# A low-rank first attention built anew, and seven score banks in the quantised attention

## Chip, cores and metric

One core of a Trainium2 chip runs the whole program. Its engines are TensorE (PE; its weight loads are listed as PEld), VectorE (DVE), ScalarE (ACT), GpSimd (POOL) and SyncE (SP, which issues the DMAs). The metric is the device time of one execution in microseconds (us).

## What is computed

Four layers of attention, cross-attention and feed-forward, each with a residual and a layer norm, over 2048 tokens of width 256 (32 sequences of 64 tokens). Two of the twelve blocks matter here.

The first attention, 16 heads of width 128, causal within a sequence, where half of each head's query and key is of low rank and half is rotated by position:

```python
q_lat = x @ Wq_down                      # width 128
q_nope, q_pe = q_lat @ Wq_up, rope(q_lat @ Wq_rope)       # per head 64 + 64
kv_lat = x @ Wkv_down                    # width 64
k_nope, k_pe = kv_lat @ Wk_up, rope(x @ Wk_rope)
v = kv_lat @ Wv_up                       # per head 128
scores = [q_nope, q_pe] . [k_nope, k_pe] * scale, causal
out = softmax(scores) @ v @ Wo
```

The last cross-attention is quantised: 16 heads of width 16, every token sees all 2048 keys.

```python
attn = fq_unsigned(softmax(q_int . k_int))       # 8 bits by each row's maximum
out = (attn @ v_int) @ Wp + bp
```

## The kernel before

Work is tiled by 128 tokens (two sequences), so each block runs over 16 tiles; between blocks all engines meet at a barrier. Inside a block each engine has its own program, written by hand, and semaphores order them; nothing is rescheduled. PSUM has eight banks of 512 float32 columns, four in `core.lower` and four in `core.upper`.

**First attention** (`causal_attention` with `layer == 0`, names `l0a_...`). A turn of the loop does the front of tile f and the back of the tile before it. The front turns the input (L305), makes `q_lat` and `kv_lat` (L316, L318), raises them to all heads' queries, keys and values (L283; the rotated keys straight from the input, L277), rotates on DVE and adds on POOL (L437), and turns queries and keys head by head (L289). The back makes scores of 128 x 128 per head (L294) of which DVE takes the two 64 x 64 blocks that lie within a sequence and adds the mask (L483), finds the row maximum, and the exponentials, which come from Exp and Tanh on ACT head by head and five DVE passes (L499 to L509); then the probabilities are turned (L352), spread by DVE (L517), multiplied by v (L364) and by `Wo` over 16 heads (L377), and normalised (`Norm.dve`, L112). PE begins when all seven front weights have landed.

**Quantised attention** (`quantised_attention`, names `l3x_...`). Per head 2048 scores per row are made in two chunks of 1024 (L2326), which use three PSUM slots of two banks in turn. DVE takes the maximum of each chunk (L2432), then that of both (L2437) and a bias (L2441), ACT takes the exponentials of both chunks with their sums into 16-bit integers (L2385), and a DMA of SP turns each chunk (`dma_start_transpose`, L2314). Nine chunks later PE weighs the values with it (L2341). A chunk's scores wait until the exponentials three chunks back are done:

```python
if n >= SLOTS or prev:
    pe.wait_ge(exp_done, t * CHUNKS + n - SLOTS + 1)
```

The tile before is finished (output projection L2371, residual, norm) in the same steps. The loop of tiles holds three tiles in one pass, and the first tile and the end stand outside it.

Of the kernel before, what the change touches and what calls it, by code (L numbers as in the profile page):

```python
# [16 lines left out]
I16 = mybir.dt.int16  # L17
# [175 lines left out]
def causal_attention(core, layer):  # L193

# [16 lines left out]
    with Stage(core, name) as st:  # L211
# [47 lines left out]
        with nc.Block() as block:  # L259
# [205 lines left out]
            def _(dve):  # L465
# [79 lines left out]
                pipelined(dve, turn)  # L545

# [1468 lines left out]
def quantised_attention(core):  # L2015
# [12 lines left out]
    KC = 1024  # L2028
    CH = TOK // KC
    CT = KC // P  # L2030
    CHUNKS = H * CH
    SLOTS = 3
    BUFS = 16
    BY_DMA = (True,)
    TURN_LAG, PV_LAG = 5, 9
    TOTAL_STEP, RESUME, OT_STEP, Y_STEP, LAST_STEP = 6, 13, 14, 16, 19
    with Stage(core, "l3x") as st:
        wp, bp = st.sb("wp", [P, DC, D]), st.sb("bp", [P, D])
        qT, kT = st.sb("qT", [P, HP, TOK], BF16), st.sb("kT", [P, HP, TOK], BF16)
        v, v_int = st.sb("v", [P, KT, D]), st.sb("v_int", [P, KT, D], F16)  # L2040
# [3 lines left out]
        with ExitStack() as early:  # L2044
# [6 lines left out]
            qk = esb("qk", [P, 2, H, HD])  # L2051
# [168 lines left out]
        q_now = st.sb("q_now", [P, HP, P], BF16)  # L2220
        ps_now = st.sb("ps_now", [P, H])
        top2, top, bias = st.sb("top2", [P, H, CH]), st.sb("top", [P, H]), st.sb("bias", [P, H])
        total2, total, inv = st.sb("total2", [P, 3, H, CH]), st.sb("total", [P, H]), st.sb("inv", [P, H])
        e = st.sb("e", [P, BUFS, KC], I16)
        pT = st.sb("pT", [P, BUFS, CT, P], F16)
        o, oT, r = st.sb("o", [P, D]), st.sb("oT", [P, DC, P]), st.sb("r", [P, D])
        st6, mv, ve, rstd = st.sb("st6", [P, 6]), st.sb("mv", [P, 2]), st.sb("ve", [P, 1]), st.sb("rstd", [P, 1])
        (now_ready, s_made, bias_ready, exp_done, pT_made, pT_by_act, pT_by_dve, pv_made, o_taken, o_ready, oT_made, oT_ready,
         y_made, y_read, var_ready, rstd_ready) = st.signals(
            "now_ready s_made bias_ready exp_done pT_made pT_by_act pT_by_dve pv_made o_taken o_ready oT_made oT_ready "  # L2230
            "y_made y_read var_ready rstd_ready")
        pT_by_dma = st.signals(" ".join(f"pT_by_dma{b}" for b in range(BUFS)))

        slots = [lower[:, :KC], lower[:, KC:], upper[:, :KC]]
        shared = upper[:, 2 * BANK:3 * BANK]
        turn = shared.bitcast(BF16)
        oT_psum, y = shared[:, :D], shared[:, D:]
        out = upper[:, 3 * BANK:3 * BANK + D]


        def by_dma(n):
            return BY_DMA[n % len(BY_DMA)]

        TURNED = [n for n in range(CHUNKS) if not by_dma(n)]
        BY_DVE = TURNED[2::3]
        BY_ACT = [n for n in TURNED if n not in BY_DVE]

        def wait_copied(engine, t, n):

            if by_dma(n):  # L2250
                engine.wait_ge(pT_by_dma[n % BUFS], 16 * (t * (CHUNKS // BUFS) + n // BUFS + 1))
            elif n in BY_DVE:
                engine.wait_ge(pT_by_dve, t * len(BY_DVE) + BY_DVE.index(n) + 1)
            else:
                engine.wait_ge(pT_by_act, t * len(BY_ACT) + BY_ACT.index(n) + 1)

        def chunk_back(t, n, lag, new, prev):

            if n >= lag:
                return (t, n - lag) if new else None  # L2260
            return (t - 1, n - lag + CHUNKS) if prev else None

        def shared_uses(new, prev):

            uses = []
            for n in range(CHUNKS):
                at = chunk_back(0, n, TURN_LAG, new, prev)
                if at and not by_dma(at[1]):
                    uses.append(at)
                if prev and n in (OT_STEP, Y_STEP):  # L2270
                    uses.append((-1, "oT" if n == OT_STEP else "y"))
            return uses

        def wait_shared_free(engine, t, use, new, prev):

            uses = shared_uses(new, prev)
            at = uses.index(use)
            if at:
                back, who = uses[at - 1]
            elif TURNED and prev:  # L2280
                back, who = shared_uses(True, True)[-1]
                back -= 1
            else:
                return
            if who == "oT":
                engine.wait_ge(oT_ready, t + back + 1)
            elif who == "y":
                engine.wait_ge(y_read, t + back + 1)
            else:
                wait_copied(engine, t + back, who)  # L2290


        def tiles(engine, step):

            for n in range(CHUNKS):
                step(0, 0, n, True, False)
            with engine.Fori(0, TILES // 3) as i:
                for u in range(1, 4):
                    for n in range(CHUNKS):
                        step(3 * i + u, u % 3, n, True, True)  # L2300
            for n in range(LAST_STEP + 1):
                step(TILES, 1, n, False, True)

        def slot(third, n):
            return slots[(third * CHUNKS + n) % SLOTS]

        with nc.Block() as block:
            @block.sync
            def _(sp):
                for t in range(TILES):  # L2310
                    for n in range(CHUNKS):
                        if by_dma(n):
                            sp.wait_ge(exp_done, t * CHUNKS + n + 1)
                            sp.dma_start_transpose(pT[:, n % BUFS], e[:, n % BUFS].bitcast(F16)).then_inc(pT_by_dma[n % BUFS], 16)  # L2314

            @block.tensor
            def _(pe):
                def scores(t, third, n, prev):
                    h, i = n // CH, n % CH
                    rows = slice(h % 2 * ROWS, (h % 2 + 1) * ROWS)  # L2320
                    if n % (CHUNKS // 2) == 0:
                        pe.wait_ge(now_ready, 2 * t + n // (CHUNKS // 2) + 1)
                    if n >= SLOTS or prev:
                        pe.wait_ge(exp_done, t * CHUNKS + n - SLOTS + 1)
                    for b in range(KC // BANK):
                        last = nc.tensor.matmul(slot(third, n)[:, b * BANK:(b + 1) * BANK], q_now[rows, h // 2, :],  # L2326
                                                kT[rows, h // 2, i * KC + b * BANK:i * KC + (b + 1) * BANK],
                                                start=True, stop=True)
                    last.then_inc(s_made, 1)

                def turn_chunk(t, n):
                    for j in range(CT):
                        last = nc.tensor.transpose(turn[:, j * P:(j + 1) * P], e[:, n % BUFS, j * P:(j + 1) * P].bitcast(BF16),
                                                   core.ident_bf[:])
                    last.then_inc(pT_made, 1)

                def weigh_values(t, n):
                    h, i = n // CH, n % CH
                    wait_copied(pe, t, n)
                    for j in range(CT):  # L2340
                        last = nc.tensor.matmul(out[:, h * HD:(h + 1) * HD], pT[:, n % BUFS, j, :],  # L2341
                                                v_int[:, i * CT + j, h * HD:(h + 1) * HD],
                                                start=i == 0 and j == 0, stop=i == CH - 1 and j == CT - 1)
# [462 lines left out]
```

## Time and profile before

| | us |
|---|---|
| median of 3 runs (6356.16 to 6362.41) | 6359.33 |
| profiled execution, its own time | 6354.72 |
| its span in the trace | 6352.9 |
| first attention, within the span | 10.4 to 745 |
| quantised attention, loop of tiles | 4446 to 5618 |

PE is busy 75% of the span, DVE 57%, ACT 34%, POOL 13%. The shares are means over twelve blocks with different limits, so each of the two blocks has to be read alone, tile by tile or head by head. In the rows a float32 matmul stands as two MATMUL passes, so "x32" at L377 are sixteen matmuls, and a transpose by `ident` as one, so "x16" at L289 are sixteen; "128\*64 128x512" means 128 rows, 64 columns of weights, and 512 columns that move through.

### The profile page before, as it was taken

Reading aid. Unit: us, or ns where it says so; the run is one execution under the profiler, and the core shown is the slowest. Engines: PE = TensorE matmul, PEld = TensorE weight load, DVE = VectorE, ACT = ScalarE, POOL = GpSimd, SP = SyncE. Lnnn points to the kernel's source line nnn. Section 1 sums busy time; section 2 is a strip of 40 time slices with the busy share of each in tenths; the row PEclk is TensorE's granted clock in tenths of the full one; section 3 lists DMA queues with packets and bytes.
Section 4 is the critical chain, followed back from the end, with each engine's and each line's share of the span. In section 5 each row is a group of like instructions: output and inputs, shape, how many; then the busy total and the mean of one; then the engine's idle time right before and its main releaser. Section 6 shows DMA issues by size and latency. Waiting matters only on the chain. (4 is left out here: it accounts for less than half of the span.)

```text
span 6352.9 us, 70519 instructions
## 1 busy us (share of the span) xinstructions
PE 4739.2 (75%) x24587; PEld 2885.0 (45%) x24610; DVE 3625.7 (57%) x6167; ACT 2133.7 (34%) x3894; POOL 818.7 (13%) x810
## 2 busy tenths in 40 slices
PE   7888675459999996645699986765556566679998
PEld 4656453126666664433465554443112111135555
DVE  4555476756666665668556654457666666632222
ACT  3344354213232332232233331223555555531110
POOL 1111100013222221100222221000000000000000
PEclk9888787579999998867899998987555555569999
DMA  1000001010000000000100000000555565520000
GB/s 47 0 0 0 19 0 28 0 68 0 0 0 0 0 0 25 7 22 0 54 0 0 0 0 25 7 9 15 116 116 114 114 116 115 117 65 20 20 20 13
DMA packets 580155, 202.33 MB, mean 32 GB/s; under 512 B 546385, under 2 KB 571473, under 8 KB 576802
## 3 DMA queue, kind: packets, MB, share of 16 engines
q1 hardware_dynamic: 579970, 200.03, 13.9%
q8 instruction: 95, 1.56, 0.1%
q14 instruction: 90, 0.74, 0.0%
HBM read 63.64 MB, written 2.10 MB: 10 GB/s over the span
## 5 line engine op out<-in xcount | busy, mean ns | idle before, releaser
L2326 PE MATMUL psum<-l3x_kT,l3x_q_now 64*128 64x512 bf16 x1024 | 526.6, 617 | 429.6 <-ACT l3x_e L2385 414.1
L2432 DVE TENSOR_REDUCE l3x_top<-psum 128x1 f32<-128x1024 f32 x512 | 623.2, 1220 | 371.2 <-PE psum L2326 361.2
L2385 ACT ACTIVATE l3x_e<-psum,l3x_bias,l3x_ps_now 128x1024 int16<-128x1024 f32 x512 | 612.1, 1199 | 552.7 <-DVE l3x_bias L2441 552.7
L2341 PEld LDWEIGHTS psum<-l3x_v_int,l3x_pT 128*128 128x128 f16 x4096 | 144.8, 106 | 375.6 <-issue 370.4
L2326 PEld LDWEIGHTS psum<-l3x_kT,l3x_q_now 64*128 64x128 bf16 x1024 | 65.1, 106 | 529.2 <-ACT l3x_e L2385 497.9
L2670 DVE TENSOR_TENSOR l3f_h<-psum,l3f_sg 128x512 f32<-128x512 f32 x128 | 88.5, 692 | 351.3 <-PE psum L2563 351.0
L2603 ACT ACTIVATE l3f_sg<-psum 128x512 f32<-128x512 f32 x128 | 76.4, 597 | 562.0 <-PE psum L2563 562.0
L2563 PE MATMUL psum<-l3f_xT,l3f_gate_w 128*128 128x512 f32 x512 | 242.6, 596 | 2.5 <-DVE l3f_h L2670 1.8
L2563 PE MATMUL psum<-l3f_xT,l3f_up_w 128*128 128x512 f32 x512 | 241.1, 593 | 0.0
L2575 PE MATMUL psum<-l3f_down_w,l3f_h 128*128 128x256 f32 x1024 | 225.6, 379 | 0.0
L2575 PEld LDWEIGHTS psum<-l3f_down_w,l3f_h 128*128 128x128 f32 x1024 | 194.6, 190 | 38.4 <-issue 13.4
L1889 POOL TENSOR_TENSOR l1a_turning<-l1a_turning,l1a_by_sin 128x1024 f32<-128x1024 f32 x64 | 150.2, 2348 | 378.8 <-DVE l1a_by_sin L1926 378.8
L2341 PE MATMUL psum<-l3x_v_int,l3x_pT 128*128 128x16 f16 x4096 | 185.4, 177 | 4.8 <-DMA l3x_pT<-l3x_e 4.8
L277 PE MATMUL psum<-l2a_wv,l2a_xT 128*128 128x512 f32 x256 | 145.3, 732 | 57.4 <-DVE l2a_by_sin L477 57.4
L2563 PEld LDWEIGHTS psum<-l3f_xT,l3f_up_w 128*128 128x128 f32 x512 | 97.7, 191 | 123.3 <-issue 123.3
L1647 PE MATMUL psum<-l1a_wk,l1a_xT 128*128 128x512 f32 x256 | 139.5, 695 | 14.9 <-DVE l1a_by_sin L1926 14.9
L2563 PEld LDWEIGHTS psum<-l3f_xT,l3f_gate_w 128*128 128x128 f32 x512 | 97.6, 191 | 113.9 <-issue 109.9
L2658 DVE SCALAR_TENSOR_TENSOR l3f_acc<-psum,l3f_w_now,l3f_acc 128x256 f32<-128x256 f32 x128 | 62.0, 484 | 151.3 <-PE psum L2575 151.3
L112 DVE SCALAR_TENSOR_TENSOR l0a_ln_r<-X,psum 128x256 f32<-128x256 f32 x16 | 6.7, 421 | 229.1 <-PE psum L377 229.1
L2407 POOL COPY l3x_ps_now<-l3x_q_scale 128x8 f32 (+1 forms) x32 | 6.1, 189 | 1017.3 <-ACT l3x_e L2385 979.5
L1924 DVE TENSOR_TENSOR l1a_turning<-psum,l1a_cos 128x1024 f32<-128x1024 f32 x64 | 78.1, 1220 | 93.6 <-PE psum L1647 93.6
L412 ACT COPY l2a_v<-psum 128x1024 f32<-128x1024 f32 x32 | 32.4, 1013 | 282.2 <-PE psum L277 282.2
(608 smaller groups left out, 10822.7 us busy)
## 6 DMA issues: line engine op xcount, KB each, us to landing
l3x_pT<-l3x_e SPq DMA_TRANSPOSE x512, 2.8
l3f_gate_w<-in_l3f_gate SPq DMA_DIRECT2D x8, 512.0 KB, 3.7
l3f_up_w<-in_l3f_up SPq DMA_DIRECT2D x8, 512.0 KB, 4.6
l3f_down_w<-in_l3f_down SPq DMA_DIRECT2D x8, 512.0 KB, 5.7
X<-in_x SPq DMA_DIRECT2D x1, 2048.0 KB, 8.2
l0a_wo<-in_L_attn_Wo SPq DMA_DIRECT2D x1, 2048.0 KB, 13.5
l0s_ctxT<-in_ctxT SPq DMA_DIRECT2D x1, 2048.0 KB, 10.3
l0f_w<-in_l0f_w SPq DMA_DIRECT2D x1, 2048.0 KB, 16.9
```

Of the source, the lines that this page charges most:

```text
L277: last = nc.tensor.matmul(out[:, n * BANK:(n + 1) * BANK], xT[:, c, :], w[:, c, at + n * BANK:at + (n + 1) * BANK], start=c == 0, stop=c = ...
L1647: last = nc.tensor.matmul(out[:, n * BANK:(n + 1) * BANK], side[:, c, :], w[:, c, at:at + BANK], start=c == 0, stop=c == DC - 1)
L1889: nc.gpsimd.tensor_tensor(x[:], x[:], by_sin[g][:], ALU.add).then_inc(ready, 1)
L1924: nc.vector.tensor_tensor(x[:], src, cos_b, ALU.mult)
L2326: last = nc.tensor.matmul(slot(third, n)[:, b * BANK:(b + 1) * BANK], q_now[rows, h // 2, :], kT[rows, h // 2, i * KC + b * BANK:i * KC + ...
L2341: last = nc.tensor.matmul(out[:, h * HD:(h + 1) * HD], pT[:, n % BUFS, j, :], v_int[:, i * CT + j, h * HD:(h + 1) * HD], start=i == 0 and ...
L2385: nc.scalar.activation(e[:, n % BUFS, :], slot(third, n), ACT.Exp, bias=bias[:, h:h + 1], scale=ps_now[:, h:h + 1], accum_out=total2[:, th ...
L2432: nc.vector.tensor_reduce(top2[:, n // CH, n % CH:n % CH + 1], slot(third, n), X_AXIS, ALU.max)
L2563: last = nc.tensor.matmul(lower[:, at + half * BANK:at + (half + 1) * BANK], ws[:, c, ic * P:(ic + 1) * P], xT[:, c, g * GN:(g + 1) * GN], ...
L2575: last = nc.tensor.matmul(upper[:, n % 4 * BANK:n % 4 * BANK + D], h[:, u % 2, ic, tt * P:(tt + 1) * P], down_w[i][:, ic, :], start=ic == ...
L2603: nc.scalar.activation(sg[:, n % 2, :], lower[:, n % 2 * 2 * BANK:n % 2 * 2 * BANK + BANK], ACT.Silu).then_inc(sg_ready, 1)
L2670: nc.vector.tensor_tensor(h[:, u % 2, ic, :], lower[:, n % 2 * 2 * BANK + BANK:n % 2 * 2 * BANK + 2 * BANK], sg[:, n % 2, :], ALU.mult).th ...
```

## The change

**First attention.** `latent_attention` takes the place of `causal_attention` for layer 0. The up-projections of queries and keys are multiplied once at the start (`absorbed`, 16 matmuls), so per tile the query's latent part is 8 matmuls and the key's latent part is `kv_lat` itself; likewise `Wv_up` and `Wo` are multiplied once (`value_out`), so values are `kv_lat` turned back (`kv_rows`) and the output needs 8 matmuls. Scores are made only within a sequence: 32 matmuls of 64 x 64, whose results for the two sequences lie in PSUM's lower and upper 64 partitions. The causal mask is put into PSUM first by two identity matmuls 512 wide, and the scores are added to it there. Exp and Tanh take all heads in one instruction. Three tiles are under way at once, and the loads are waited for one by one.

**Quantised attention.** A head's 2048 scores lie in a pair of banks, a third bank and a single bank; pair and third exist twice, the single once, which makes seven banks. Maxima are taken in the order pair, third, single, exponentials in the order single, pair, third. One DMA turns the whole head. Values are weighed per head, in steps set by `PV_STEP`; sums are made in halves of a tile; POOL brings the query rows in a buffer twice as large. The loop of tiles holds one tile in a pass.

```diff
 def causal_attention(core, layer):
+    if layer == 0:
+        return latent_attention(core)
...
+                def turn(i, parity, at):
+                    if has(at, -1):
+                        pe.wait_ge(p_ready, i)
...
+                        for n in range(NP):
+                            last = nc.tensor.transpose(area_a[:, n * P:(n + 1) * P], flat(s[:, 2 * n:2 * n + 2, :]), core.ident[:])
+                        last.then_inc(pT_made, 1)
+                    if has(at, 0):
...
+                        for b in range(2):
+                            nc.tensor.matmul(per_head(area_c[:, b * BANK:(b + 1) * BANK], NP), core.ident[:],
+                                             over_heads(mask[:], NP), start=True, stop=False)
+                        for h in range(H):
+                            for seq in HALVES:
+                                last = nc.tensor.matmul(area_c[seq, h * SEQ:(h + 1) * SEQ], qT[:, h % 2, h // 2, seq],
+                                                        kT[:, h % 2, h // 2, seq], start=False, stop=h % NP == NP - 1)
+                        last.then_inc(s_made, 1)
...
+                    if has(at, 0):
+                        dve.wait_ge(s_made, i + 1)
+                        nc.vector.tensor_reduce(top[:], per_head(area_c, H), X_AXIS, ALU.max)
+                        dve.drain()
+                        nc.vector.tensor_tensor(s[:], per_head(area_c, H), over_last(top[:], SEQ), ALU.subtract).then_inc(shifted, 1)
...
-            with engine.Fori(0, TILES // 3) as i:
-                for u in range(1, 4):
-                    for n in range(CHUNKS):
-                        step(3 * i + u, u % 3, n, True, True)
...
+        SPANS = {"pair": (0, 2), "third": (2, 3), "single": (3, 4)}
+        MAX_ORDER, EXP_ORDER = ("pair", "third", "single"), ("single", "pair", "third")
...
+            with engine.Fori(1, TILES) as t:
+                for h in range(H):
+                    step(t, h, True, True)
...
+                for n in range(TILES * H):
+                    sp.wait_ge(exp_done, GROUPS * (n + 1))
...
+                    sp.dma_start_transpose(pT[:, n % T_BUFS], e[:, n % E_BUFS].bitcast(F16)).then_inc(turned[n % T_BUFS], 16)
...
+                    back = 1 if part == "single" else 2
+                    if h >= back or prev:
+                        pe.wait_ge(exp_done, (t * H + h - back) * GROUPS + exps_before(part))
```

On PE, in a turn of the first attention, the second half of the turn stood like this before (one row is one line's matmuls; `wv_up`, `wo` are the weights, `pT` the probabilities turned):

```order
L283 MATMUL psum<-l0a_wk_up,l0a_kv_lat 128x512 x2
L277 MATMUL psum<-l0a_wk_rope,l0a_xT 128x512 x4
L283 MATMUL psum<-l0a_wv_up,l0a_kv_lat 128x512 x4
L349 REGISTER_ALU
L352 MATMUL psum<-ident,l0a_s 128x128 x8
L357 REGISTER_ALU
L289 MATMUL psum<-ident,l0a_q 128x128 x8
L357 REGISTER_ALU
L289 MATMUL psum<-ident,l0a_q 128x128 x8
L364 MATMUL psum<-l0a_pT,l0a_v 128x128 x16
L289 MATMUL psum<-ident,l0a_k 128x128 x16
L377 MATMUL psum<-l0a_wo,l0a_oT 128x256 x16
```

and the first 12 rows of a turn now stand like this (`absorbed` and `kv_rows` as above):

```order
L654 MATMUL psum<-ident,l0a_s 128x128 x8
L665 MATMUL psum<-l0a_mask,ident 128x512 x2
L669 MATMUL psum<-l0a_kT,l0a_qT 64x64 x32
L673 REGISTER_ALU
L678 MATMUL psum<-l0a_wk_rope,l0a_xT 128x512 x4
L682 REGISTER_ALU
L686 MATMUL psum<-ident,l0a_xc 128x128 x2
L695 MATMUL psum<-l0a_q_lat,l0a_absorbed 128x128 x8
L706 MATMUL psum<-l0a_pT,l0a_kv_rows 64x512 x4
L720 MATMUL psum<-l0a_xT,l0a_wq_down 128x128 x2
L722 MATMUL psum<-l0a_xT,l0a_wkv_down 128x128 x2
L726 MATMUL psum<-ident,l0a_kv_lat 64x64 x4
```

Of the 16 value matmuls of 128 x 128 four of 64 x 512 are left, the turns of q and k, here 32 matmuls, are 16 and come later in the turn, and the scores have become 32 small matmuls behind two for the mask.

On DVE, one head of the quantised attention before:

```order
L2431 REGISTER_ALU
L2432 TENSOR_REDUCE l3x_top<-psum 128x1
L2431 REGISTER_ALU
L2432 TENSOR_REDUCE l3x_top<-psum 128x1
L2437 TENSOR_REDUCE l3x_top<-l3x_top 128x1
L2441 TENSOR_SCALAR l3x_bias<-l3x_top,l3x_ps_now 128x1
```

and now:

```order
L2766 REGISTER_ALU
L2767 TENSOR_REDUCE l3x_top<-psum 128x1
L2766 REGISTER_ALU
L2767 TENSOR_REDUCE l3x_top<-psum 128x1
L2769 TENSOR_REDUCE l3x_top<-l3x_top 128x1
L2772 ISA
L2773 TENSOR_SCALAR l3x_bias<-l3x_top,l3x_ps_now 128x1
L2766 ISA
L2767 TENSOR_REDUCE l3x_top<-psum 128x1
```

The two maxima of 1024 are now three, of which the rows show the last two (512 wide each), and the last row is the next head's pair.

On PE, a head in a step that also weighs values, before:

```order
L2326 MATMUL psum<-l3x_kT,l3x_q_now 128x512 x2
L2341 MATMUL psum<-l3x_v_int,l3x_pT 128x16 x8
L2324 REGISTER_ALU
L2326 MATMUL psum<-l3x_kT,l3x_q_now 128x512 x2
L2341 MATMUL psum<-l3x_v_int,l3x_pT 128x16 x8
```

and now:

```order
L2636 REGISTER_ALU
L2639 MATMUL psum<-l3x_kT,l3x_q_now 128x512 x2
L2636 REGISTER_ALU
L2639 MATMUL psum<-l3x_kT,l3x_q_now 128x512
L2636 ISA
L2639 MATMUL psum<-l3x_kT,l3x_q_now 128x512
L2647 MATMUL psum<-l3x_v_int,l3x_pT 128x16 x16
```

A head's four score matmuls stand in three groups with a wait each, and the sixteen value matmuls follow the single bank's.

## Rows read from the trace of the kernel before

**Rows 1.** Busy us (xcount) of PE, PEld, DVE, ACT, POOL; PEclk; DMA share; GB/s.

```profile
10.40:745.00 734.60, 614.52 (x2784) 432.09 (x2784) 390.80 (x657) 293.72 (x721) 124.77 (x96) 0.86 0.02 7
4446.00:5618.00 1172.00, 703.92 (x5194) 230.15 (x5194) 744.90 (x1176) 639.39 (x1039) 31.62 (x79) 0.50 0.58 115
```

**Rows 2.** The same view: a tile of the first attention; some of layer 1's attention.

```profile
347.30:391.10 43.80, 38.04 (x171) 26.70 (x170) 24.43 (x41) 17.92 (x45) 7.77 (x6) 0.84 0.00 0
1485.00:1546.00 61.00, 58.28 (x298) 38.72 (x297) 38.71 (x42) 18.68 (x22) 16.37 (x10) 1.00 0.00 1
```

**Rows 3.** Timeline, PE, first attention: start us, us, engine line op out<-in xcount [idle before <-releaser].

```profile
392.02 1.91 PE L289 MATMUL psum<-ident,l0a_k 128*128 128x128 f32 x16
393.77 7.07 PE L377 MATMUL psum<-l0a_wo,l0a_oT 128*128 128x256 f32 x32
...
401.55 2.02 PE L294 MATMUL psum<-l0a_kT,l0a_qT 128*128 128x128 f32 x16 [0.49 <-DVE l0a_ln_r L112]
...
403.95 0.65 PE L318 MATMUL psum<-l0a_xT,l0a_wkv_down 128*64 128x128 f32 x4
...
406.42 1.88 PE L283 MATMUL psum<-l0a_wq_up,l0a_q_lat 128*128 128x512 f32 x4
...
368.18 3.70 PE L277 MATMUL psum<-l0a_wk_rope,l0a_xT 128*128 128x512 f32 x8 [0.60 <-DVE l0a_by_sin L477]
```

**Rows 4.** Timeline, PE, the cross-attention after it: two matmuls with weights 64 wide.

```profile
831.75 3.65 PE L650 MATMUL psum<-l0s_k_own,l0s_qT 128*64 128x512 f32 x16
835.23 0.95 PE L713 MATMUL psum<-l0s_v_pairs,l0s_pT 128*64 128x18 f32 x28
```

**Rows 5.** Timeline, DVE and POOL of the first attention.

```profile
374.08 1.17 DVE L475 TENSOR_TENSOR l0a_k<-psum,l0a_cos 128x1024 f32<-128x1024 f32 x1
...
375.17 0.68 DVE L476 SCALAR_TENSOR_TENSOR l0a_by_sin<-psum,l0a_sin 128x512 f32<-128x512 f32 x1
...
376.53 2.45 POOL L437 TENSOR_TENSOR l0a_k<-l0a_k,l0a_by_sin 128x1024 f32<-128x1024 f32 x1 [1.24 <-DVE l0a_by_sin L477]
376.86 2.67 DVE L501 SCALAR_TENSOR_TENSOR l0a_s<-l0a_s,l0a_e 128x512 f32<-128x512 f32 x1
...
379.61 0.69 DVE L503 SCALAR_TENSOR_TENSOR l0a_s<-l0a_s,l0a_e 128x512 f32<-128x512 f32 x1
...
382.18 1.04 POOL L441 TENSOR_TENSOR l0a_s<-l0a_s,l0a_inv 128x512 f32<-128x512 f32 x1 [3.20 <-DVE l0a_inv L509]
```

**Rows 6.** Timeline: PE's first work of the first attention.

```profile
23.38 0.69 PE L305 MATMUL psum<-ident,l0a_xc 128*128 128x128 f32 x2 [23.38 <-DMA l0a_wv_up<-in_L_attn_Wv_up]
```

**Rows 7.** Timeline, quantised attention, head after head.

```profile
4900.87 0.21 DVE L2441 TENSOR_SCALAR l3x_bias<-l3x_top,l3x_ps_now 128x1 f32<-128x1 f32 x1
...
4901.20 1.21 ACT L2385 ACTIVATE l3x_e<-psum,l3x_bias,l3x_ps_now 128x1024 int16<-128x1024 f32 x1 [1.80 <-DVE l3x_bias L2441]
...
4902.55 1.03 PE L2326 MATMUL psum<-l3x_kT,l3x_q_now 64*128 64x512 bf16 x2 [2.06 <-ACT l3x_e L2385]
...
4903.61 1.23 DVE L2432 TENSOR_REDUCE l3x_top<-psum 128x1 f32<-128x1024 f32 x1 [0.38 <-PE psum L2326]
...
4905.15 0.21 DVE L2441 TENSOR_SCALAR l3x_bias<-l3x_top,l3x_ps_now 128x1 f32<-128x1 f32 x1
...
4907.79 1.24 PE L2341 MATMUL psum<-l3x_v_int,l3x_pT 128*128 128x16 f16 x40
```

**Rows 8.** Groups by line and shape: xcount | busy us, mean ns | idle before us <-releasers.

```profile
L2603 ACT ACTIVATE l3f_sg<-psum 128x512 f32<-128x512 f32 x128 | 76.4, 597 | 562.0 <-PE psum L2563 562.0
...
L1936 DVE TENSOR_TENSOR l1a_slots<-psum,l1a_enz 128x512 f32<-128x512 f32 x32 | 21.7, 679 | 0.5 <-PE psum L1669 0.5
```

**Rows 9.** Timeline, quantised attention, after two ends of a pass of the loop of tiles.

```profile
4735.33 2.36 DVE L2432 TENSOR_REDUCE l3x_top<-psum 128x1 f32<-128x1024 f32 x2 [3.36 <-issue]
...
4957.57 2.35 DVE L2432 TENSOR_REDUCE l3x_top<-psum 128x1 f32<-128x1024 f32 x2 [5.33 <-issue]
```

**Rows 10.** The tile l3x_pT: duration ns min/median/max of its DMA issues.

```profile
L2314 SPq DMA_TRANSPOSE l3x_pT<-l3x_e x512: 1231/1262/2743, 4452.0 to 5617.6; - x171
```

More of the change, by code:

```diff
@@ L2236, in quantised_attention @@
[L2236 to L2255, printed above, removed]
@@ L2274, in wait_shared_free @@
[L2274 to L2290, printed above, removed]
@@ new lines, in quantised_attention, with place @@
+        bank = [lower[:, n * BANK:] for n in range(4)] + [upper[:, n * BANK:] for n in range(4)]
+        out, aside = upper[:, 3 * BANK:3 * BANK + D], upper[:, 3 * BANK + D:]
+        SPANS = {"pair": (0, 2), "third": (2, 3), "single": (3, 4)}
+        MAX_ORDER, EXP_ORDER = ("pair", "third", "single"), ("single", "pair", "third")
+        def place(h, part):
+            if part == "single":
+                return bank[6][:, :BANK]
+            if part == "pair":
+                return bank[0 if h % 2 == 0 else 4][:, :2 * BANK]
+            return bank[2 if h % 2 == 0 else 3][:, :BANK]
@@ new lines, in keys, with exps_before @@
+        def keys(part):
+            first, last = SPANS[part]
+            return slice(first * BANK, last * BANK)
+        def exps_before(part):
+            return EXP_ORDER.index(part) + 1
+        def tiles(engine, step):
+            for h in range(H):
+                step(0, h, True, False)
+            with engine.Fori(1, TILES) as t:
+                for h in range(H):
+                    step(t, h, True, True)
+            for h in range(LAST_STEP + 1):
+                step(TILES, h, False, True)
@@ L2307, in quantised_attention, with weighed @@
+        def weighed(h, new, prev):
+            now = [n for n in range(H) if PV_STEP[n] == h] if new else []
+            before = [n for n in range(H) if PV_STEP[n] == h + H] if prev else []
+            return [(-1, n) for n in before] + [(0, n) for n in now]
         with nc.Block() as block:
@@ L2328, in scores, with weigh_values @@
                                                 start=True, stop=True)
                     last.then_inc(s_made, 1)
[L2331 to L2343, printed above, removed]
+                def weigh_values(t, h):
+                    pe.wait_ge(turned[h], 16 * (t + 1))
+                    for j in range(KT):
+                        last = nc.tensor.matmul(out[:, h * HD:(h + 1) * HD], pT[:, h, j, :], v_int[:, j, h * HD:(h + 1) * HD],
+                                                start=j == 0, stop=j == KT - 1)
@@ L2405, in bring @@
                 def bring(t, half):
-                    heads, pairs = (slice(half * n // 2, (half + 1) * n // 2) for n in (H, HP))
+                    heads = slice(half * H // 2, (half + 1) * H // 2)
+                    pairs = slice(half * HP // 2, (half + 1) * HP // 2)
                     nc.gpsimd.tensor_copy(ps_now[:, heads], q_scale[:, t, heads])
-                    nc.gpsimd.tensor_copy(q_now[:, pairs, :], qT[:, pairs, bass.ts(t, P)]).then_inc(now_ready, 1)
+                    for odd in range(2):
+                        pool.drain()
+                        rows = slice(odd * ROWS, (odd + 1) * ROWS)
+                        mine = q_now[rows, heads, :].rearrange("p (n two) r -> p n two r", two=2)[:, :, odd, :]
+                        last = nc.gpsimd.tensor_copy(mine, qT[rows, pairs, bass.ts(t, P)])
+                    last.then_inc(now_ready, 1)
+                    pool.drain()
                 def inverse_root(t):
```

521 lines of the change are left out of this document (390 added, 131 removed).

## The prediction

> **What bounds the kernel now.** First the windows: busy time by engine in each of the two blocks that the change touches, since means over the span mix twelve blocks [rows 1]. The first attention takes 734.6 us, of which PE is busy 614.5 at a mean granted clock of 0.86; no other engine reaches 400. A tile alone says the same: 38.0 of 43.8 us [rows 2]. There PE's own work is the bound, so the matmuls have to become fewer. The loop of the quantised attention takes 1172 us, and nobody is full: DVE 745, PE 704, ACT 639, with PE at a granted clock of 0.50, the lower level (1.2 GHz), throughout [rows 1]. So a loop of waits is the bound, and the timeline names it [rows 7]. The bias starts at 4900.87, ACT's first exponentials at 4901.20 and they last 1.21. PE, which waits for their bank, starts at 4902.55 and takes 1.03. DVE's maximum of what PE made starts at 4903.61 and takes 1.23, and the next bias starts at 4905.15. That is 4.28 us a head: 0.33 + 1.21 + 0.14 + 1.03 + 0.03 + 1.23 + 0.31. Sixteen heads make 68.5 of the 73.25 us per tile (1172 / 16). The other 4.75 are the tile's finish and the ends of a pass, where DVE idles 3.36 to 5.33 us and nothing in the program released it [rows 9]. About 1.4 of idle is in every head anyway (4.28 less the two maxima's 2.36, 0.31 from them to the bias and the bias's 0.21), so an end costs 2.0 to 3.9, about 3.0. Four ends are 12 us, or 0.75 a tile, and leave about 4.0 for the finish.
>
> **First attention, PE.** Times at the higher clock, from [rows 3]. A turn in steady state has 26 transposes at 1.91 / 16, 3.1 us; the mask, four passes 512 wide like the 1.88 of L283; the rotated keys, unchanged, 3.70; the query's latent part, 8 matmuls of 128 x 128 as in L294, 2.02; the two down-projections 2 x 0.65 = 1.3; the output, half of L377's matmuls, 3.54; the rotated queries 1.88; `kv_rows`, 4 small matmuls, 0.4. That is 17.8. Two terms have no row of their own. The values are 8 passes 512 wide with weights 64 wide, alternately into lower and upper partitions. L650, also 64 wide, makes 16 such passes in 3.65, 0.23 each, where L277 needs 0.46 each [rows 3, 4]. So two halves run together there, and I take 1.83 (3.70 if they did not). The scores are 64 passes of 64 x 64. L713 with 18 columns needs 0.95 / 28 = 0.034 a pass, L294 with 128 columns 0.126. So between 2.2 and 8.1; I take 2.4, since the two sequences alternate as in L650. The sum is **22.0 us** (up to 29.6), against 38.0.
>
> **First attention, the other engines.** Does the softmax fit under 22? A turn starts with 0.95 of transposes, then mask and scores, done at 5.2. DVE's maximum and subtraction over 1024 columns at 1.2 each [rows 5] end at 7.9, with hand-over times of about 0.1 to 0.2. ACT's exponentials and Tanh, each about 1.2 as for 1024 columns [rows 7], end at 10.3. DVE is at the keys' rotation until 11.6 (1.17 + 0.68 + 0.68, behind PE's 3.70), and then POOL adds for 2.45. While POOL adds, DVE's pass took 2.67 in place of 0.69 [rows 5], so two of the passes last until POOL ends, about 14.5. The other two at 1.38, the sum at 1.38 and the reciprocal end at 18.9, and POOL's product, 2 x 1.04, at 21.1. PE wants that result at the next turn's start, at 22.0. So PE stays the bound with only one us to spare: the mask on PE costs 1.88 there, and what it takes off DVE, passes from PSUM like the 0.68 of [rows 8], four a tile, comes off this chain. By the same rows DVE sums to about 18, ACT to 13.4, POOL to 8. I take **22.5** a turn, as the two limits are nearly equal.
>
> The stage: PE's first work waited for the last weight until 23.38 [rows 6]; the first turns now wait only for theirs. I estimate three filling turns until 64 us after the program's start (PE work of about 6, 15 and 19, with 14 of waits from about 10), 13 full turns x 22.5 = 292, and three emptying turns of 20, 21 and 11. That ends near 409, where it was 745: **336 us saved**. What can be off here is a turn of 22 to 24, plus or minus 13 to 20.
>
> **Quantised attention.** Costs for 512 columns: DVE 0.68, ACT 0.60, and 0.76 with the sum that the 1.21 for 1024 contains above a copy [rows 7, 8]. Three loops replace the one. The pair's bank returns after two heads: 0.33 + 0.76 (single first) + 1.21 + 0.14 + PE 1.03 + 0.03 + DVE's three maxima 1.14 + 0.60 + 0.68 + 0.31 = 6.22 for two heads, 3.11 each. The single's returns in each head: 0.33 + 0.76 + 0.14 + PE 0.6 + 0.03 + 0.68 + 0.31, 2.9. DVE's own work is about 2.9, ACT's 0.76 + 1.21 + 0.76 = 2.7, PE's 4 x 0.51 and 16 value matmuls at 1.24 / 40, 0.5, in all 2.6. So **3.11 a head**, by the pair's loop with DVE close behind; of a head's 4.28 DVE waited 1.4, and now 0.2 is left. Five of a tile's steps weigh values of two heads, which costs PE 0.5 more in them, still under 3.11.
>
> The wait that is added is at the loop's end. Every tile is one pass now, so 14 ends at 3.0 in place of 4: 42 us. DVE, waiting there, keeps back the next bias and thus ACT. The finish keeps its 4.0 a tile. So 16 x (16 x 3.11 + 4.0) + 42 = 902, and for POOL's larger first memset I add 2: 904, **268 us saved**.
>
> SP's queue turns a head in one DMA. Two issues of 1.26 [rows 10] are 2.5 us if the time goes with the size, under 3.11, and the values are weighed several heads later, so the landing is covered. The bound below is one issue's 1.26, the one above two of the longest, 5.49.
>
> **The sum.** The profiled execution had 6354.7; 336 + 268 = 604 off gives 5751. The median of the runs was 4.6 longer, so **5755 us**.
>
> **Rivals.** *A. PE falls to the lower clock once a turn in the first attention.* It does now: a tile's mean of 0.84 [rows 2], between full and half, is 0.32 of the 43.8 us at half, 14 us, in which 7 us are lost. Were it as long in the new turn, 13 x 7 = 91 us would be added: 5846. For it: turns of only 22 with six waits for other engines, and 16 transposes in a row. Against it: the attention of layer 1, where transposes are mixed in too, held 1.00 with PE busy 58.3 of 61.0, and the waits that remain here are short. The Trainium skill ("TensorE: Matmul & The Clock Gate", Part 4: PE-mode transpose) says that a transpose does not count as PE's work for the full clock; by that rule the 26 transposes would bring A about, and layer 1's rows speak against its being enough. Chance 0.15.
>
> *B. The 64-wide matmuls don't run in pairs* (other addresses than L650's): 29.6 a turn, 13 x 7.6 = 99, 5854. Chance 0.08.
>
> *C. PE rises to the higher clock in the quantised attention*, as it is now busy 2.6 of 3.1: the pair's loop falls to 5.7 for two heads, DVE's 2.9 binds, 256 x 0.22 = 56 less, 5699. For it: the share of busy time; against: a wait in each group, and 0.50 in all of the block now. Chance 0.10.
>
> *D. The transposes are the bound*, by contention of their writes: at 3.6 us a head 256 x 0.48 = 123, 5878. Chance 0.07.
>
> *E. Slower than before.* One mechanism: SP's queue serves a 2048-wide transpose so slowly that heads wait for it. To eat 604 us it would have to take 3.11 + 604 / 256 = 5.47 a head; only twice the longest issue, 5.49, comes there, and 1.26 is the median [rows 10]. From there on it decides, and the time is 6360 or more. Chance 0.02.
>
> *F. The new first attention is bound by a chain and gains nothing*, so that only the second part does what it says: 5755 + 336 = 6091. Against it: PE's 38 us of work are plainly gone. Chance 0.03.
>
> **How the numbers follow.** The forecast, 5755 plus or minus about 45 (a turn of 22 to 24, ends of a pass at 2.0 to 3.9, DVE late by 0.1 a head), has 0.55. C's 5699 less 14 gives the lower end, 5685; D's 5878 plus a little the upper, 5885, so that E, F and what is left over stand outside. A measurement of this kernel can tell about 0.2%, 13 us, from no change. Faster by more than that: all but E, and a little for what I did not think of, 0.97; slower 0.02; same 0.01.
>
> **What would show it.** In the first attention: turns 22.5 us apart, PE busy nearly throughout, a clock above 0.9, first work ahead of 23.38, and POOL's product shortly before PE's transposes of `s`; a clock of 0.7 there would be A, values of 3.7 us B, and turns set by POOL's product a softmax chain longer than mine. In the quantised attention: biases 3.1 us apart, PE waiting for the pair's exponentials at 0.50, an idle of 3 to 5 us of DVE at each tile's end, and a DMA share of about 0.75 (0.58 x 1172 / 904); PE at 1.00 would be C, and PE waiting on `l3x_pT` D. The prediction is wrong if the saving is not about 336 and 268 by block, even if the sum fits.

## The result and the profile after

The changed kernel takes 5673.12 us (median; 5669.94 to 5684.3) where the kernel before takes 6357.74: a ratio of 0.8926, 95% interval 0.891 to 0.8941. The saving is 685 us. The forecast was 5755 with a range of 5685 to 5885, a saving of 604: the direction and the two places were right, and the time lies 12 us below the range.

The profiled execution has a span of 5668.1 us. Cut by the tiles that the instructions name, the first attention ends at 390.0 where it ended at 744.8, 355 us earlier (forecast 336), and the quantised attention with what it prepares takes 1028.0 in place of 1348.5, 320 us less (forecast 268). The other blocks together are 9 us shorter; layer 1's attention, which no kernel here changes, took between 1070.5 and 1080.5 us in all the traces of this study, so a difference of less than about 10 us between two profiled totals tells nothing about an edit, and small edits are read in their own block below.

The windows of the kernel after, with the columns of [rows 1]: the first attention, one of its turns, and 16 tiles of the quantised attention.

```profile
10.40:390.00 379.60, 351.65 (x2656) 237.04 (x2656) 263.35 (x304) 212.49 (x260) 125.96 (x80) 0.98 0.05 15
150.97:172.04 21.07, 20.87 (x164) 14.18 (x163) 16.63 (x20) 13.02 (x16) 7.89 (x5) 1.00 0.00 0
4099.00:4935.00 836.00, 686.36 (x5179) 235.32 (x5179) 747.38 (x1449) 716.67 (x1539) 53.95 (x105) 0.50 0.85 160
```

A turn takes 21.1 us, of which PE works 20.9 at the full clock (1.00); before, a tile took 43.8 at 0.84 [rows 2]. In the quantised attention DVE is busy 747 of 836 us, ACT 717 and PE 686, still at 0.50. Before it was 745, 639 and 704 in 1172 [rows 1]: DVE and PE do about the same work and ACT 77 us more, but of DVE's 427 us of waiting 89 are left.

PE's timeline over that turn answers to [rows 3]:

```profile
150.97 2.08 PE L669 MATMUL psum<-l0a_kT,l0a_qT 128*64 128x64 f32 x64
152.99 3.70 PE L678 MATMUL psum<-l0a_wk_rope,l0a_xT 128*128 128x512 f32 x8
156.52 0.38 PE L686 MATMUL psum<-ident,l0a_xc 128*128 128x128 f32 x2
156.74 1.95 PE L695 MATMUL psum<-l0a_q_lat,l0a_absorbed 128*128 128x128 f32 x16
158.62 1.93 PE L706 MATMUL psum<-l0a_pT,l0a_kv_rows 64*64 64x512 f32 x8
...
163.76 3.62 PE L753 MATMUL psum<-l0a_value_out,l0a_oT 128*128 128x256 f32 x16
167.21 1.88 PE L762 MATMUL psum<-l0a_wq_rope,l0a_q_lat 128*128 128x512 f32 x4
169.29 1.09 PE L654 MATMUL psum<-ident,l0a_s 128*128 128x128 f32 x8 [0.20 <-POOL l0a_s L847]
170.22 1.88 PE L665 MATMUL psum<-l0a_mask,ident 128*128 128x512 f32 x4
172.04 2.08 PE L669 MATMUL psum<-l0a_kT,l0a_qT 128*64 128x64 f32 x64
```

There is one wait in the turn, 0.20 us ahead of the transposes of the probabilities, on POOL's product: PE and the softmax chain end within 0.2 us of each other. The mask (L665) takes 1.82 us from its start to that of the scores.

In the quantised attention, the timeline around the start of a tile (4299.60 is the bias of its first head) answers to [rows 7] and [rows 9]:

```profile
4296.26 0.21 DVE L2773 TENSOR_SCALAR l3x_bias<-l3x_top,l3x_ps_now 128x1 f32<-128x1 f32 x1
...
4296.78 2.42 DVE L2767 TENSOR_REDUCE l3x_top<-psum 128x1 f32<-128x1024 f32 x3 [0.31 <-PE psum L2639]
...
4298.62 1.46 PE L2639 MATMUL psum<-l3x_kT,l3x_q_now 64*128 64x512 bf16 x3
...
4299.60 0.21 DVE L2773 TENSOR_SCALAR l3x_bias<-l3x_top,l3x_ps_now 128x1 f32<-128x1 f32 x1 [0.17 <-issue]
4299.73 2.42 DVE L2767 TENSOR_REDUCE l3x_top<-psum 128x1 f32<-128x1024 f32 x3
...
4302.46 0.21 DVE L2773 TENSOR_SCALAR l3x_bias<-l3x_top,l3x_ps_now 128x1 f32<-128x1 f32 x1
...
4303.03 1.23 DVE L2767 TENSOR_REDUCE l3x_top<-psum 128x1 f32<-128x1024 f32 x1 [0.36 <-PE psum L2639]
```

Between the tiles there is nothing to see: the biases are 3.34 us apart across the end of a pass, and DVE goes on 0.3 us after the last bias. Within a tile, away from its finish, heads take 2.86 and 3.30 in turn, 3.08 on average; after the short one DVE waits 0.36 for PE's pair. A whole tile is 52.72 us.

### The profile page after: what moved, and what is told of

Same layout as the page of the kernel before. It is cut to its first block and busy times, and to the rows that moved or that the text cites. A ratio compares the mean times of both kernels' runs of the same rounds, so it can differ in the third digit from the quotient of the medians.

```text
span 5668.1 us, 70568 instructions
## 1 busy us (share of the span) xinstructions
PE 4468.2 (79%) x24482; PEld 2696.5 (48%) x24482; DVE 3510.2 (62%) x6102; ACT 2135.6 (38%) x3945; POOL 847.1 (15%) x827
## 5 line engine op out<-in xcount | busy, mean ns | idle before, releaser
L2694 ACT ACTIVATE l3x_e<-psum,l3x_bias,l3x_ps_now 128x512 int16<-128x512 f32 (+1 forms) x768 | 697.4, 916 | 144.6 <-DVE l3x_bias L2773 140.5
L2767 DVE TENSOR_REDUCE l3x_top<-psum 128x1 f32<-128x512 f32 (+1 forms) x768 | 619.1, 862 | 27.5 <-PE psum L2639 25.7
L2639 PEld LDWEIGHTS psum<-l3x_kT,l3x_q_now 64*128 64x128 bf16 x1024 | 85.5, 105 | 458.1 <-ACT l3x_e L2694 412.8
L2647 PEld LDWEIGHTS psum<-l3x_v_int,l3x_pT 128*128 128x128 f16 x4096 | 129.5, 105 | 154.1 <-issue 147.6
L2647 PE MATMUL psum<-l3x_v_int,l3x_pT 128*128 128x16 f16 x4096 | 152.6, 175 | 6.3 <-DMA l3x_pT<-l3x_e 6.3
L2694 ACT ACTIVATION_READ_ACCUMULATOR l3x_e<-psum,l3x_bias,l3x_ps_now 128x1 f32 x768 | 152.1, 198 | 0.0
L2309 DVE TENSOR_TENSOR l1a_a<-psum,l1a_causal 128x1024 f32<-128x1024 f32 x32 | 39.1, 1224 | 145.1 <-PE psum L2045 145.1
```

The source lines that it names most:

```text
L2639: last = nc.tensor.matmul(place(h, part)[:, b * BANK:(b + 1) * BANK], q_now[rows, h, :], kT[rows, h // 2, (first + b) * BANK:(first + b + ...
L2647: last = nc.tensor.matmul(out[:, h * HD:(h + 1) * HD], pT[:, h, j, :], v_int[:, j, h * HD:(h + 1) * HD], start=j == 0, stop=j == KT - 1)
L2694: nc.scalar.activation(e[:, h % E_BUFS, keys(part)], place(h, part), ACT.Exp, bias=bias[:, h:h + 1], scale=ps_now[:, h:h + 1], accum_out=t ...
L2767: nc.vector.tensor_reduce(top3[:, h, g:g + 1], place(h, part), X_AXIS, ALU.max)
```

## Experiments

Times are medians. The kernel before took between 6355.67 and 6359.18 beside these runs, and the changed kernel's 5673 is what they are compared with.

**How long a pass of the loop is.** The largest miss was the loop's end, forecast at 3.0 us in each of 14 places and not there at all. Two kernels make the pass longer again.

```diff
-            with engine.Fori(1, TILES) as t:
-                for h in range(H):
-                    step(t, h, True, True)
+            with engine.Fori(0, TILES // 3) as i:
+                for u in range(1, 4):
+                    for h in range(H):
+                        step(3 * i + u, h, True, True)
```

> The changed kernel with three tiles in one pass of the quantised loop (5 passes, 4 ends), all else as it is. Theory 1, the length of a pass decides: an end was dear before because the engines' programs for three tiles had to be loaded again; so DVE's idle of 2 to 5 us that nothing released comes back at the ends, instruction packets in this block go from 13 to some 50 or more, and the time goes from 5673 to 5679 to 5687 us. Theory 2, an end costs nothing because with seven banks the engines run far enough ahead at it, whatever its length: no such idle, 5670 to 5677 us, packets as they are.

Three tiles in a pass: 5701.07 us, ratio 0.8971 (0.8956 to 0.8986), 28 slower in the medians, of which the trace finds 17 in the loop; layer 1's attention, which the edit does not touch, took 9.5 us longer in this trace. Where the bias of the next tile's first head came 3.3 us after the last, it now comes 7.9, 7.3, 7.7 and 7.4 us after it at the four ends: 4.2 us each. The timeline at the first of these:

```profile
4303.09 0.21 DVE L2774 TENSOR_SCALAR l3x_bias<-l3x_top,l3x_ps_now 128x1 f32<-128x1 f32 x1
...
4305.29 0.77 ACT L2695 ACTIVATE l3x_e<-psum,l3x_bias,l3x_ps_now 128x512 int16<-128x512 f32 x1
...
4307.14 1.88 PE L2640 MATMUL psum<-l3x_kT,l3x_q_now 64*128 64x512 bf16 x4 [4.67 <-ACT l3x_e L2695]
...
4308.20 2.42 DVE L2768 TENSOR_REDUCE l3x_top<-psum 128x1 f32<-128x1024 f32 x3 [4.90 <-PE psum L2640]
```

The DMA view over the loop has a row for each queue (packets, MB, share of 16 engines); of the three-tile kernel the two that load instructions are

```profile
q8 instruction: 50, 0.82, 0.4%
q14 instruction: 57, 0.47, 0.2%
```

and of the changed kernel, with one tile in a pass,

```profile
q8 instruction: 5, 0.08, 0.0%
q14 instruction: 9, 0.07, 0.0%
```

107 packets of instructions were loaded inside the loop, against 14; in the kernel before it was 51 and 56, also 107, with the same three tiles in a pass. The expected idle showed itself in another place than I wrote: it is PE that stands still for 4.67 us, and DVE waits for PE. The profile puts PE's wait down to ACT, but what PE needs there, the pair's exponentials of two heads earlier, had ended at 4302.4; PE starts 4.7 us after that. The half of the query rows that it needs had been brought too, as POOL had stood idle for 23.8 us when it started on the other half at 4306.32. So the wait was not one on data. Of the 107 packets six were loaded in the 7.9 us from the last bias of this pass to the first of the next (4303.1 to 4311.0), and four in the 49 us of the tile before.

> The same with two tiles in a pass (7 passes after two tiles outside), which halves the step in length: 292 instructions of DVE and some 750 of PE, where the kernel before had 329 and 1080. Theory 1: if the limit lies below that, idle as in the three-tile loop at 6 ends and 5680 to 5692 us; if it lies above, no idle and 13 to 25 instruction packets. Theory 2: no idle, 5670 to 5677 us.

Two tiles in a pass: 5701.93 us, 0.8972 (0.8957 to 0.8987). The pitch at the six ends is 6.32, 6.15, 6.17, 5.82, 5.91 and 6.01 us in place of 3.3, 2.8 more at each, with 10 and 43 packets. Here the engine that stands still is another:

```profile
4301.47 1.46 PE L2642 MATMUL psum<-l3x_kT,l3x_q_now 64*128 64x512 bf16 x3
...
4302.05 0.21 DVE L2776 TENSOR_SCALAR l3x_bias<-l3x_top,l3x_ps_now 128x1 f32<-128x1 f32 x1
...
4305.55 2.42 DVE L2770 TENSOR_REDUCE l3x_top<-psum 128x1 f32<-128x1024 f32 x3 [3.29 <-PE psum L2642]
```

PE has gone on into the next pass and made its first head's pair and third by 4302.9, and DVE begins on them only at 4305.55. Of the first queue (q8) no packet is loaded in this loop after 4300, of the second (q14) 34 are. So with three tiles PE waits and both queues load at the end, with two DVE waits and one queue loads; that q8 brings PE's program fits this, but is not shown by itself.

So the end of a pass has no price of its own: with one tile it costs nothing, with two 2.8 us, with three 4.2. That the engines run far enough ahead to hide it (theory 2) is excluded, since two and three tiles have the same seven banks. That the programs have to be loaded again is what the packets say. Which length begins to cost lies between one tile and two for DVE (93 and 185 of its instructions in the trace of a pass), and for PE between two and three (652 and 978 matmul rows).

**Each part alone.** The first has the new first attention and the old quantised one; the second is the reverse, by this edit:

```diff
-    if layer == 0:
-        return latent_attention(core)
```

> Only the first attention is new, the quantised attention is that of before. If the two parts add and the trace's cut is right, the first attention ends 362 us earlier: 6358 - 362 = 5996 us. By the recorded terms 336 us: 6022. A part that depends on the other would show as a sum of the two savings that differs from 685 us by more than 15.

> Only the quantised attention is new, the first attention is that of before. If the parts add: 6358 - 323 = 6035 us. By the recorded term of 268 us: 6090.

They took 6011.28 (ratio 0.9457, 0.9442 to 0.9473) and 6037.40 (0.9495, 0.9479 to 0.9511), 347 and 321 us saved. Their sum is 667 and the whole 685; I had set 15 as the bound. In the traces the two blocks do add: the first attention ends at 389.2 in the one, and in the other the quantised block takes 1028.9 us, as in the kernel with both. The rest lies in other blocks, and in the old first attention, which ended at 751.7 in the second kernel's trace and at 744.8 in the first of before. Its cause stays open.

**The mask: PE or DVE.** The words of the change name this step, and the forecast gave it 1.88 us of PE a turn against DVE's passes, without a rival of its own. Here DVE adds it as before:

```diff
-                        for b in range(2):
-                            nc.tensor.matmul(per_head(area_c[:, b * BANK:(b + 1) * BANK], NP), core.ident[:],
-                                             over_heads(mask[:], NP), start=True, stop=False)
...
-                        nc.vector.tensor_reduce(top[:], per_head(area_c, H), X_AXIS, ALU.max)
+                        nc.vector.tensor_tensor(s[:], per_head(area_c, H), over_heads(mask[:], H), ALU.add)
+                        dve.drain()
+                        nc.vector.tensor_reduce(top[:], s[:], X_AXIS, ALU.max)
```

> The changed kernel with the mask added by DVE as before, in place of the two identity matmuls (DVE reads the scores once, adds, takes maximum and difference from the result). Theory 1, a turn of 21.15 us is bound by PE and by the softmax chain at once, and the chain runs through PE's rotated keys, behind which DVE waits 1.10 us: without 1.88 of mask on PE the keys come 1.88 earlier, DVE is at its own work until some 1.6 earlier, so a turn falls by 1.6 to about 19.5 and the time by 14 x 1.6 = 22, to 5651 us. Theory 2, what DVE does is the dear part: its added pass of 1.23 makes a turn 0 to 1.2 longer, 5673 to 5690 us.

5652.65 us, 0.8889 (0.8877 to 0.8901): 20 us faster than the changed kernel, and the intervals lie apart. In the changed kernel DVE's rotation of the keys waits for PE in each turn:

```profile
196.61 1.23 DVE L873 TENSOR_TENSOR l0a_s<-psum,l0a_top 128x1024 f32<-128x1024 f32 x1
...
198.93 1.22 DVE L861 TENSOR_TENSOR l0a_k_rot<-psum,l0a_cos 128x1024 f32<-128x1024 f32 x1 [1.10 <-PE psum L678]
```

With the mask on DVE, the window of one turn, and DVE's and PE's timeline in the next:

```profile
183.26:202.93 19.67, 19.34 (x159) 13.55 (x159) 17.76 (x20) 12.93 (x16) 7.82 (x6) 1.00 0.00 0
```

```profile
206.08 1.23 DVE L868 TENSOR_TENSOR l0a_s<-psum,l0a_mask 128x1024 f32<-128x1024 f32 x1
206.21 3.70 PE L675 MATMUL psum<-l0a_wk_rope,l0a_xT 128*128 128x512 f32 x8 [0.17 <-DVE l0a_q_sin L860]
207.38 1.22 DVE L870 TENSOR_REDUCE l0a_top<-l0a_s 128x16 f32<-128x1024 f32 x1
208.68 1.23 DVE L872 TENSOR_TENSOR l0a_s<-l0a_s,l0a_top 128x1024 f32<-128x1024 f32 x1
209.95 1.23 DVE L858 TENSOR_TENSOR l0a_k_rot<-psum,l0a_cos 128x1024 f32<-128x1024 f32 x1
```

DVE's added 1.23 us stand where it used to wait 1.10 us for PE's rotated keys: now it comes to them (L858) with no wait. Of PE's 1.82 the turn gets 1.4 shorter, 21.1 to 19.7. So in this kernel the identity matmuls are the dearer place for the mask.

The same with the pass that multiplies by the 0/1 mask turned into a subtraction:

```diff
-                        nc.vector.scalar_tensor_tensor(s[:], s[:], 2.0, over_heads(keep[:], H), ALU.subtract, ALU.mult)
+                        nc.vector.tensor_scalar(s[:], s[:], 2.0, None, ALU.subtract)
```

> As the kernel with the mask on DVE, and the pass that multiplies with the 0/1 mask (1.23 us for 1024 columns) only subtracts (about 0.68, as the other pass with one input), since the masked places are zero there anyway. If the chain is still ahead of PE, a turn falls by up to 0.55 more, to 19.0 to 19.2, where PE's own 19.0 stands: 5643 to 5651 us. If PE is the bound already at 19.5, no change against the kernel with the mask on DVE.

5646.89 us, 0.8883 (0.887 to 0.8896), not to be told from the one before. Its turns are 19.6 us, as there: POOL's product now ends 0.35 us ahead of PE's transposes, and the wait that is left in PE's turn is 0.42 us for DVE's rotation of the queries, which the pass doesn't touch. So by its time this is the second case, no change, though PE alone is not the bound there.

**Do the small matmuls run in pairs?** The 32 score matmuls in another order:

```diff
-                        for h in range(H):
-                            for seq in HALVES:
+                        for seq in HALVES:
+                            for h in range(H):
```

> The changed kernel with the first attention's 32 small score matmuls in another order: all heads of the lower sequence, then all of the upper, so that neighbours go to the same half of the partitions. Now 64 passes take 2.08 us. Theory 1, two neighbours in different halves run together: without that 64 columns cost an eighth of the 0.46 that 512 cost, 0.058 a pass, 3.7 in all; PE and the softmax chain both get 1.6 longer and the time 14 x 1.6 = 23, 5696 us (at the 0.126 of 128 columns 8.1, and 5757). Theory 2, each pass waits for its weights anyway: 2.1 to 2.3 us, 5668 to 5678.

5704.97 us, 0.8976 (0.8963 to 0.899). PE's timeline of one turn:

```profile
207.02 3.77 PE L669 MATMUL psum<-l0a_kT,l0a_qT 128*64 128x64 f32 x64
```

3.77 us in place of 2.08, 0.059 a pass against 0.0325, and turns of 22.74. Theory 1 holds, by 32 us where I had 23. The Trainium skill ("TensorE: Matmul & The Clock Gate", Part 3: Packing small matmuls, the mechanism) says that matmuls on different parts of the array overlap. The trace agrees: the same work takes 2.08 us in one order and 3.77 in the other.

**The loops through the banks.** The exponentials in the order pair, third, single:

```diff
-        MAX_ORDER, EXP_ORDER = ("pair", "third", "single"), ("single", "pair", "third")
+        MAX_ORDER, EXP_ORDER = ("pair", "third", "single"), ("pair", "third", "single")
```

> The changed kernel with the exponentials in the order pair, third, single. Theory 1, the heads' pace is that of loops through the banks, and the single bank stands in one only: its return then has 1.19 + 0.76 + 0.77 of ACT in it, 0.33 + 2.72 + 0.14 + 0.61 + 0.03 + 0.68 + 0.31 = 4.82 a head, and the time is 5673 + 256 x (4.82 - 3.08) = 6118 us. Theory 2, DVE's own work is the pace (2.86 of 3.08): less than 20 us more.

6072.59 us (two runs), 0.9553 (0.9536 to 0.9571). The biases stand 4.76 and 4.77 us apart (expected 4.82):

```profile
4493.11 0.21 DVE L2773 TENSOR_SCALAR l3x_bias<-l3x_top,l3x_ps_now 128x1 f32<-128x1 f32 x1
...
4496.23 0.60 PE L2639 MATMUL psum<-l3x_kT,l3x_q_now 64*128 64x512 bf16 x1 [2.24 <-ACT l3x_e L2694]
4496.88 0.69 DVE L2767 TENSOR_REDUCE l3x_top<-psum 128x1 f32<-128x512 f32 x1 [1.45 <-PE psum L2639]
...
4497.88 0.21 DVE L2773 TENSOR_SCALAR l3x_bias<-l3x_top,l3x_ps_now 128x1 f32<-128x1 f32 x1
```

So the seven banks alone gain nothing; with the wrong order a head is slower than the 4.28 of before. The total is 45 us under the expected, as a tile's finish, 3.4 us above the heads in the changed kernel, hides in DVE's waits here: a tile is 16 x 4.77 and about 1 more.

**PE's clock.** Scores over 128 rows, half of them zeros:

```diff
-    FULL_ROWS = False
+    FULL_ROWS = True
```

> The changed kernel with the quantised scores made over all 128 rows (the other head's rows hold zeros in the query, so the result is the same) in place of 64. Theory 1, PE's clock in this block follows from how much of the array its matmuls use: the granted clock rises from 0.50 towards 1, the pair's matmuls take about 0.5 in place of 1.0, the two heads' loop falls from 6.16 to DVE's own 5.8, and the time by some 128 x 0.36 = 46, to 5627 us. Theory 2, it follows from PE's waits alone, which are as they were: clock 0.50, heads at 3.08, 5668 to 5678 us.

5675.05 us, 0.8924 (0.8912 to 0.8937): no change in the total. The window of the loop:

```profile
4099.00:4930.00 831.00, 590.87 (x5076) 249.74 (x5155) 751.40 (x1459) 719.88 (x1545) 50.22 (x105) 0.57 0.86 160
```

Neither theory: the clock rises, but only to 0.57 on average, PE's work falls by some 90 us, and the pair's two matmuls still take 1.06 where the heads' pace is set; the block is 6 us shorter. What would bring the clock to 1.00 there stays open.

**The tile's finish.** In the next kernel the output projection is in two steps, in the one after two of DVE's passes are on POOL; in both, the norm on DVE also starts one head later than its sum:

```diff
-                    if prev and h == Y_STEP:
+                    if prev and h == Y_STEP - 1:
                         pe.wait_ge(oT_ready, t)
-                        for c in range(DC):
-                            last = nc.tensor.matmul(aside, oT[:, c, :], wp[:, c, :], start=c == 0, stop=c == DC - 1)
-                        last.then_inc(y_made, 1)
+                        nc.tensor.matmul(aside, oT[:, 0, :], wp[:, 0, :], start=True, stop=False)
+                    if prev and h == Y_STEP:
+                        nc.tensor.matmul(aside, oT[:, 1, :], wp[:, 1, :], start=False, stop=True).then_inc(y_made, 1)
...
                         nc.vector.tensor_tensor(r[:], core.X[:, t - 1, :], r[:], ALU.add)
+                    if prev and h == Y_STEP + 2:
```

> The changed kernel with the two matmuls of the output projection in two steps (one head earlier the first), and the norm on DVE in two steps. Now the head after the projection takes 5.49 us in place of 3.1, as both matmuls (2.07 at half clock) stand ahead of its scores. Theory 1, PE has 0.5 us to spare in a head, so a half of 1.03 costs 0.5 to 0.8 in each of two heads and a tile falls by 1.0 to 1.5: 15 x 1.25 = 19, 5654 us. Theory 2, the stall is DVE's norm (1.9 us in a row), whatever PE does: less than 0.5 a tile, 5666 to 5675 us.

5677.15 us, 0.8929 (0.8917 to 0.8942). The heads after the projection take 3.56, 3.80, 3.92 and 3.18 in place of 3.06, 5.49, 2.86 and 3.30: spread out, and in all 0.25 less a tile. Theory 1 falls; theory 2 is not shown by it either, as the norm was moved in the same edit.

```diff
-                        nc.vector.tensor_tensor(o[:], o[:], v_scale[:], ALU.mult).then_inc(o_ready, 1)
+                    nc.gpsimd.tensor_tensor(o[:], o[:], v_scale[:], ALU.mult).then_inc(o_ready, 1)
...
-                        nc.vector.tensor_tensor(r[:], core.X[:, t - 1, :], r[:], ALU.add)
+                    nc.gpsimd.tensor_tensor(r[:], r[:], core.X[:, t, :], ALU.add).then_inc(r_ready, 1)
...
+                    if prev and h == Y_STEP + 2:
+                        dve.wait_ge(r_ready, t)
```

> The changed kernel with two passes of a tile's finish (the product with the values' scale and the residual's sum, 0.43 us each) on POOL in place of DVE. Theory 1, DVE is so full in this block that every pass of the finish costs its own time: 0.86 and two drains, some 1.0 a tile, 15 us, 5658. Theory 2, the finish is waits between engines, and a hand-over more makes it longer or leaves it: 5670 to 5690 us.

5668.77 us, 0.8916 (0.8904 to 0.8928), within the noise of the total. In its own block it gives 11.7 us (1016.3 against 1028.0), 0.7 a tile where 1.0 was expected, though the total does not show it. The heads say where: the one that lost the product with the values' scale falls from 3.87 to 3.37, and the four around the projection (3.06, 4.46, 3.74 and 3.20) from 14.71 to 14.46 in all. Those 0.25 are what the kernel with the split projection gained too, whose norm also starts a head later, with the residual's sum still on DVE. So theory 1 holds for the product, and for the sum no gain of its own is shown.

> The parts that made the changed kernel faster, together: the mask on DVE, the 0/1 pass as a subtraction, and the two passes of the finish on POOL. If they add, and the finish gives 15: 5647 - 15 = 5632 us; if the finish gives nothing, 5640 to 5655.

Together: 5642.53 us, 0.8877 (0.8865 to 0.889), 31 us under the changed kernel and the fastest here, but not apart from the kernel with the mask on DVE and the subtraction (5646.89). The quantised block gives 8.5 us in this run.

## Why the prediction missed, step by step

**The loop's end failed.** The prediction took 3.0 us from the idle in [rows 9] and multiplied it by 14, as if the price went with the jump. It goes with the length of the pass: 0 with one tile, 2.8 with two, 4.2 with three. The same edit that made the passes more numerous made them short enough to cost nothing, so the 42 us of the sum were 0. The trace of before held the hint: 107 packets of instructions in this loop, and an idle that nothing in the program released. Nor was 3.0 the price there: [rows 9] show two of that loop's four ends, and all four idle 3.36, 5.33, 3.24 and 3.35 us, which less the 1.4 of every head is 2.4 on average. The range carried 2.0 to 3.9 for an end and never 0, and that alone puts the time outside it: 5755 less 42 is 5713, and the three smaller misses below, 9, 8 and 18 us, give 5678.

**Sizes.** The head's pace by the pair's loop was forecast at 3.11 and came at 3.08, 256 x 0.03 = 8 us; that such a loop sets the pace is what the other order of the exponentials shows (4.77 against an expected 4.82), and DVE's 0.36 of waiting for PE's pair in every second head. The finish was taken at 4.0 a tile and is 3.4 (52.72 less 16 x 3.08): 9 us. The filling turns were forecast to end at 64, and the first transposes of the probabilities start at 63.8. The turn of the first attention was taken at 22.5 and is 21.1: 13 x 1.4 = 18 us. PE's sum was 22.0 against 20.9. Of that 0.4 is the scores in pairs, taken at 2.4 and 2.02 from their start to the next (3.77 without pairs); the rest is that the sum added the durations of rows, and each row holds about 0.1 us in which the next group has already begun: L753's 3.62 against 3.45 from its start to the next. The chain was sized at 21.1 and is 21.0. That the two were nearly equal was right; adding 0.5 for it was too much, the wait is 0.20.

**The mask** cost PE 1.82, as forecast. But the prediction let what it takes off DVE come off the chain as if that were a gain. It had DVE's rotation behind PE's keys, and did not draw from it that the mask puts those keys off as well, so that DVE waits 1.10 us for them in its place: on DVE the mask is 20 us cheaper.

**The rivals.** A did not come: the clock is 1.00 in a turn with 26 transposes, with PE busy 20.9 of 21.1. The Trainium skill ("TensorE: Matmul & The Clock Gate", Part 4: PE-mode transpose) says that a transpose does not count as PE's work for the full clock; by this turn that did not decide here. B did not: the scores run in pairs. Its price was too high for them, as they take 3.77 unpaired and not 8.1, and cost 32 us; what unpaired values would cost was not tried. C did not: 0.50 in the loop. D and E did not: the tile `l3x_pT` of the kernel after lists its issues as

```profile
L2628 SPq DMA_TRANSPOSE l3x_pT<-l3x_e x256: 1465/1802/3165, 4095.0 to 4932.0; - x128
```

1.80 us for a whole head, not 2 x 1.26 [rows 10], with a DMA share of 0.85 where 0.75 was expected; PE waited for `l3x_pT` in 3.6 of the loop's 836 us. D's 3.6 us a head had no row behind it. F did not: the first attention gave 355 us.

## What to carry to other kernels

An idle at the end of a loop's pass that nothing in the program releases is no fixed price of the jump: look at how many packets of instructions are loaded inside the loop, and try a shorter pass before costing one. When two engines bound a stage at once, a step moved from one to the other pays only where the receiver waited, so look for the wait that it could fill: here DVE waited 1.10 us a turn for just the engine that had been given its mask. And sum an engine's work from start to start in the timeline, not from the rows' durations.

## What was not expected of the hardware

Passes of two and three tiles cost 2.8 and 4.2 us at each end, with 53 and 107 instruction packets in the loop against 14 with one. With two it is DVE that stands still, with three PE; and the profile names ACT as the releaser of PE's wait there, though the exponentials that PE needs had been done for 4.7 us. Scores over 128 rows, half of them zeros, raised the granted clock from 0.50 to 0.57 with the same waits. A transpose twice as large was issued in 1.80 us where half of it took 1.26.
